# A residual graph convolution with layer norm: a longer ring for W^T, an earlier start of one block's d, and another order of the last batch

**Profile.** One profiled execution on the slowest core, in us unless ns is written; L12 is line 12 of the kernel. 1 busy time (PEld: TensorE's weight loads), 2 busy tenths in 40 slices (PEclk: granted clock), 3 DMA queues, 4 the chain that ended last, 5 costly groups with the idle time before them and its releaser, 6 DMA issues.

```text
span 468.1 us, 7545 instructions
## 1 busy us (share of the span) xinstructions
PE 387.9 (83%) x2128; PEld 192.5 (41%) x2128; DVE 401.2 (86%) x1158; ACT 262.7 (56%) x1027; POOL 0.7 (0%) x6
## 2 busy tenths in 40 slices
PE   3945986998798997988888997988888997988980
PEld 1943532554334542443434542553334542443420
DVE  1798799899998999989998989898998999986264
ACT  2956531553638636674648635674648636674733
POOL 0000000000000000000000000000000000000000
PEclk9999899999899999998999998999999999999995
DMA  7999899997998899999999899998999899981011
GB/s 267 412 400 396 318 351 404 350 379 255 409 397 339 293 389 406 348 356 321 368 381 336 315 402 366 356 376 324 398 374 341 304 402 407 341 318 47 0 46 45
DMA packets 58071, 152.54 MB, mean 326 GB/s; under 512 B 6576, under 2 KB 12720, under 8 KB 57904
## 3 DMA queue, kind: packets, MB, share of 16 engines
q1 hardware_dynamic: 55728, 144.20, 81.4%
q10 hardware_dynamic: 2304, 7.87, 4.9%
HBM read 147.85 MB, written 4.19 MB: 325 GB/s over the span
## 4 chain that ended last, share of the span: by engine, by line
DVE 45%; PE 24%; DMA 19%; issue 5%; ACT 4%; SPq 1%; ACTq 0%; DVEq 0%
DMA L<-in_adj_t_dram 19%; DVE K L301 17%; DVE K L308 16%; PE acc L252 14%; PE psM L239 9%; DVE xz L353 5%; ACT low L459 2%; DVE xz L358 2%; DVE xs L345 1%; PE psY L262 1%; ACT psY L476 1%; DVE nwt L317 1%; DVE inv L314 1%; ACT psY L502 1%; DVE deg L333 1%
## 5 line engine op out<-in xcount | busy, mean ns | idle before, releaser
L252 PE MATMUL acc<-K,xs 128*64 128x512 f32 x640 | 186.0, 609 | 11.4 <-issue 9.8
L301 DVE TENSOR_TENSOR K<-K,L 128x1024 f32<-128x1024 f32 (+4 forms) x192 | 174.2, 908 | 21.0 <-DMA L<-in_adj_t_dram 20.3
L308 DVE SCALAR_TENSOR_TENSOR K<-K,A 128x1024 f32<-128x1024 f32 (+4 forms) x192 | 173.3, 906 | 0.0
L459 ACT ACTIVATE low<-psM 128x512 f32<-128x512 f32 x192 | 112.9, 596 | 67.0 <-PE psM L239 64.3
L252 PE MATMUL acc<-low,xs 128*64 128x512 f32 x384 | 126.1, 625 | 26.4 <-DVE xs L345 26.4
L239 PE MATMUL psM<-ident,K 128*128 128x128 f32 x960 | 125.3, 280 | 20.9 <-DVE K L308 19.4
L239 PEld LDWEIGHTS psM<-ident,K 128*128 128x128 f32 x960 | 105.1, 142 | 84.7 <-DVE K L308 47.1
L459 ACT ACTIVATE K<-psM 128x128 f32<-128x128 f32 (+2 forms) x96 | 35.8, 381 | 94.0 <-PE psM L239 93.8
L252 PEld LDWEIGHTS acc<-K,xs 128*64 128x64 f32 x640 | 48.3, 138 | 71.4 <-issue 69.0
L252 PEld LDWEIGHTS acc<-low,xs 128*64 128x64 f32 x384 | 32.5, 141 | 87.8 <-issue 52.8
L488 ACT ACTIVATE xz<-xz,shift,rstd 128x64 f32<-128x64 f32 x96 | 41.6, 433 | 0.0
(11 more groups left out here) (40 smaller groups left out, 141.7 us busy)
## 6 DMA issues: line engine op xcount, KB each, us to landing
K<-in_adj_dram SPq DMA_DIRECT2D x40, 448.0 KB, 6.0
L<-in_adj_t_dram SPq DMA_DIRECT2D x40, 448.0 KB, 5.9
K<-in_adj_dram SPq DMA_DIRECT2D x32, 512.0 KB, 5.9
L<-in_adj_t_dram SPq DMA_DIRECT2D x32, 512.0 KB, 4.5
K<-in_adj_dram SPq DMA_DIRECT2D x40, 384.0 KB, 5.7
L<-in_adj_t_dram SPq DMA_DIRECT2D x40, 384.0 KB, 5.7
K<-in_adj_dram SPq DMA_DIRECT2D x40, 320.0 KB, 6.3
L<-in_adj_t_dram SPq DMA_DIRECT2D x40, 320.0 KB, 5.9
```

The source lines that it names most:

```text
L252: last = nc.tensor.matmul(acc[h * C:(h + 1) * C, m * SQ:(m + 1) * SQ], xs[:, I * S + r, :], moving(I, 2 * m + h, r), start=(I == 0 and r = ...
L301: nc.vector.tensor_tensor(row_piece(p), row_piece(p), ring_piece(b * NP + p), ALU.add).then_inc(sum_done, 1)
L308: nc.vector.scalar_tensor_tensor(row_piece(p), row_piece(p), 1.0, a_piece(p), ALU.mult, ALU.mult, accum_out=part[:, t, k:k + 1]).then_inc( ...
L459: nc.scalar.activation(to, psM[:, g % S, 0:n * P], ACT.Copy, accum_out=part[:, J * S + c, 2 + I:3 + I]).then_inc(k_low, 1)
```

**Starting point.**

- time, median of 3 runs: 470.17 us (467.11 to 473.38)
- the profiled execution: 469.86 us, span 468.1 us
- busy: PE, VectorE, ScalarE: 387.9, 401.2, 262.7 us
- DMA: 152.54 MB, mean 326 GB/s
- chain that ended last: VectorE 45%, PE 24%, DMA 19%, issue 5%, ScalarE 4%

**Task.**

```python
def _L0_gnn_ref(x, W, U, w_scale):          # W = adj: (8, 2048, 2048), U: (2048, 16), x: (8, 2048, 64)
    Ws = 0.5 * (W + jnp.swapaxes(W, -1, -2))
    A = jax.nn.sigmoid(U @ U.T)
    K = Ws * A[None, :, :]
    deg = jnp.maximum(K.sum(axis=-1), EPS)
    d = jax.lax.rsqrt(deg)
    K = K * d[:, :, None] * d[:, None, :]
    return w_scale * jnp.einsum('bnm,bmc->bnc', K, x)

x = _layernorm(x + _L0_gnn_ref(x, adj, L0_gnn_U, L0_gnn_w_scale), axis=-1)
```

**Modification.** Half of y (m = 1) is drained into the second half of xs instead of a buffer of its own, and the ring takes the 512 columns: 3808 instead of 3296. Block 1's d is begun behind piece 16 instead of 18, and its root moves from ScalarE's ninth to its sixth mirrored chunk of the block. In batch 0, piece 0 is multiplied before piece 1 is added, and x is loaded after the 21st sigmoid instead of the 5th. In the last batch the turns of blocks 2 and 3 run by halves of y. Its layer norm's first half is normalised on ScalarE, the second half by both engines, and ScalarE drains the second half of y behind the first half's normalising.

```diff
--- before.py
+++ after.py
@@ -39,7 +39,7 @@
 
 
 
-    RING = 3296
+    RING = 3808
     RING_AT, RING_FREE, held = [], [], []
     for g in range(B * NP):
         n = PIECES[g % NP][3] - PIECES[g % NP][2]
@@ -67,7 +67,12 @@
              for I in range(S)]
     NTURNS = 2 * NT
 
+
+    LAST_TURNS = [(I, r, m) for m in range(2) for I in (2, 3) for r in range(S)]
+
     def turn_at(b, I, r, m):
+        if b == B - 1 and I >= 2:
+            return b * NTURNS + 4 * S + LAST_TURNS.index((I, r, m))
         return b * NTURNS + I * 2 * S + TURNS[I].index((r, m))
 
 
@@ -81,7 +86,7 @@
 
 
     CHAIN = [("scale", I, k) for I in range(S) for k in range(7)]
-    SCALE_AT = {0: (0, 10), 1: (0, 18), 2: (1, 0), 3: (1, 3)}
+    SCALE_AT = {0: (0, 10), 1: (0, 16), 2: (1, 0), 3: (1, 3)}
     RESIDUAL_AT = 16
     NORM_AT = 7
 
@@ -109,7 +114,8 @@
         UT = low[2, 1][:, :, :].rearrange("p r q -> p (r q)")
         xz = sb("xz", [P, 3, NT, C])
         xs = sb("xs", [P, NT, C])
-        yT = sb("yT", [P, 2, SQ])
+
+        yT = [sb("yT0", [P, SQ])[:, :], xs[:, NT // 2:, :].rearrange("p t c -> p (t c)")]
         ident = sb("ident", [P, P])
         PART = 2 + S
         part = sb("part", [P, NT, PART])
@@ -192,6 +198,7 @@
         shift_ready = sem("shift_ready")
         norm_done = sem("norm_done")
         last_done = sem("last_done")
+        act_last_done = sem("act_last_done")
         halves = (slice(0, NT // 2), slice(NT // 2, NT))
 
         block = ctx.enter_context(nc.Block())
@@ -210,13 +217,14 @@
                     if RING_FREE[g]:
                         sp.wait_ge(sum_done, RING_FREE[g])
                     sp.dma_start(ring_piece(g), packed(adj_t, b, p)).then_inc(piece_in[p], 16)
-            for h in range(2):
-                sp.wait_ge(last_done, h + 1)
-                sp.dma_start(out[B - 1, :, h * NT * C // 2:(h + 1) * NT * C // 2],
-                             xz[:, (B - 1) % 3, halves[h], :].rearrange("p t c -> p (t c)")).then_inc(
+            for done, count, first, end in ((act_last_done, 1, 0, NT // 2), (last_done, 1, NT // 2, 3 * NT // 4),
+                                            (act_last_done, 2, 3 * NT // 4, NT)):
+                sp.wait_ge(done, count)
+                sp.dma_start(out[B - 1, :, first * C:end * C],
+                             xz[:, (B - 1) % 3, first:end, :].rearrange("p t c -> p (t c)")).then_inc(
                                  out_done[(B - 1) % 2], 16)
             for b in (B - 2, B - 1):
-                sp.wait_ge(out_done[b % 2], 16 * (b // 2 + 1) + 16 * (b == B - 1))
+                sp.wait_ge(out_done[b % 2], 16 * (b // 2 + 1) + 32 * (b == B - 1))
 
         @block.tensor
         def _(pe):
@@ -260,13 +268,13 @@
                     pe.wait_ge(zsq_ready, b)
                 for q in range(S):
                     last = nc.tensor.transpose(psY[:, m * SQ + q * P:m * SQ + (q + 1) * P],
-                                               yT[:, m, q * P:(q + 1) * P], ident[:, :])
+                                               yT[m][:, q * P:(q + 1) * P], ident[:, :])
                 last.then_inc(y_ready, 1)
 
             def stage(b, I):
                 chunks = [(b, I, J, c) for J, c in CHUNKS[I]] if b < B else []
                 bt, It = (b, I - 1) if I else (b - 1, S - 1)
-                turns = [(bt, It, r, m) for r, m in TURNS[It]] if bt >= 0 else []
+                turns = [(bt, It, r, m) for r, m in TURNS[It]] if bt >= 0 and (bt < B - 1 or It < 2) else []
                 ys = [(b - 1, 0), (b - 1, 1)] if b else []
                 for kind, n in STAGES[I]:
                     for _ in range(n):
@@ -284,9 +292,9 @@
             for b in range(B):
                 for I in range(S):
                     stage(b, I)
-            for n, (r, m) in enumerate(TURNS[S - 1]):
-                product(B - 1, S - 1, r, m)
-                if n == S + 1:
+            for n, (I, r, m) in enumerate(LAST_TURNS):
+                product(B - 1, I, r, m)
+                if n == 2 * S + 1:
                     transpose_y(B - 1, 0)
             transpose_y(B - 1, 1)
 
@@ -401,9 +409,11 @@
                 for k in range(4):
                     rsqrt_step(k, 1, var[:, cols], zsum[:, cols], rstd[:, cols], cols, rstd_ready, ln_step, 3 * n)
                 dve.wait_ge(rstd_ready, n + 1)
-                for t in range(NT // 2 * h, NT // 2 * (h + 1)):
-                    last = normalise_tile(B - 1, t)
-                last.then_inc(last_done, 1)
+                nc.vector.tensor_tensor(shift[:, cols], nmean[:, cols], rstd[:, cols], ALU.mult).then_inc(shift_ready, 1)
+                if h:
+                    for t in range(NT // 2, 3 * NT // 4):
+                        last = normalise_tile(B - 1, t)
+                    last.then_inc(last_done, 1)
 
             def extra(b, p, half):
 
@@ -425,9 +435,13 @@
                 sum_piece(b, 0)
                 for p in range(NP):
                     extra(b, p, 0)
+                    first = b == 0 and p == 0
+                    if first:
+                        times_a(b, p)
                     if p + 1 < NP:
                         sum_piece(b, p + 1)
-                    times_a(b, p)
+                    if not first:
+                        times_a(b, p)
                     extra(b, p, 1)
             for k in range(7):
                 scale_step(B - 1, 2, k)
@@ -463,7 +476,7 @@
                 act.wait_ge(product_done, turn_at(b, S - 1, S - 1, m) + 1)
                 if b:
                     act.wait_ge(y_ready, 2 * (b - 1) + m + 1)
-                nc.scalar.copy(yT[:, m, :], acc[:, m * SQ:(m + 1) * SQ]).then_inc(yT_ready, 1)
+                nc.scalar.copy(yT[m], acc[:, m * SQ:(m + 1) * SQ]).then_inc(yT_ready, 1)
 
             def root_of_deg(b, I):
                 cols = slice(I * S, (I + 1) * S)
@@ -503,6 +516,13 @@
                                                 bias=nmean[:, t:t + 1], accum_out=zsq[:, t:t + 1])
                 last.then_inc(zsq_ready, 1)
 
+            def last_normalise(h, first, end):
+                act.wait_ge(shift_ready, B - 1 + h)
+                for t in range(first, end):
+                    last = nc.scalar.activation(xz[:, (B - 1) % 3, t, :], xz[:, (B - 1) % 3, t, :], ACT.Identity,
+                                                bias=shift[:, t:t + 1], scale=rstd[:, t:t + 1])
+                last.then_inc(act_last_done, 1)
+
             def last_root(h):
                 cols, n = halves[h], B - 1 + h
                 act.wait_ge(var_ready, n + 1)
@@ -520,7 +540,7 @@
             act.dma_start(wsc[:, :], w_scale.partition_broadcast(P)).then_inc(s_in, 16)
             for k in range(NO):
                 sigmoid(k)
-                if k == S:
+                if k == 20:
                     load_x(0)
             act.wait_ge(part_zero, 1)
             for b in range(B):
@@ -542,7 +562,7 @@
                     mirror(b, 1, J, c)
                     if b >= 2:
                         normalise(b - 2, CHUNK_BASE[1] + n)
-                    if n == 8:
+                    if n == 5:
                         root_of_deg(b, 1)
 
                 for n, (J, c) in enumerate(CHUNKS[2]):
@@ -566,12 +586,14 @@
                     load_x(b + 1)
             root_of_var(B - 2)
             store(B - 2)
-            for m in range(2):
-                drain_y(B - 1, m)
-            for h in range(2):
-                last_squares(h)
-            for h in range(2):
-                last_root(h)
+            drain_y(B - 1, 0)
+            last_squares(0)
+            last_root(0)
+            last_normalise(0, 0, NT // 2)
+            drain_y(B - 1, 1)
+            last_squares(1)
+            last_root(1)
+            last_normalise(1, 3 * NT // 4, NT)
 
         @block.gpsimd
         def _(pool):
```

**Outcome.** New time over old: 1.0114, so slower.

The changed kernel takes 475.6 us (474.8 to 478.0) against 470.3 before: ratio 1.0114, 95% interval 1.0066 to 1.0162. It is slower by 1.1%, 5.4 us. The forecast was 468 us, within 461 to 474.

A forecast was written before the change was run, and what follows sets the result against it. The prediction took VectorE to bound the kernel, with PE and the transfers a little behind. From 470.2 us it took 7 for ring and batch 0, added 4 for block 1's wait and 0.7 for the tail: about 468 us, range 461 to 474.

The forecast's parts named there:

- VectorE bounds the kernel, and the change can win only its idle time: Whole kernel: VectorE is busy 401 of 468 us, so only its idle time and the tail can be won.
- Ring and batch 0: VectorE's waits for W^T: longer ring saves 0.7 us a batch, 5 in all; batch 0's new order 2 more.
- The wait at block 1's sums: VectorE behind piece 16 waits 1.4 us for ScalarE's last diagonal copy; net cost 0.5 to 1 us a batch, some 4.
- The credit for an earlier xs: In return for block 1's early d, xs comes a net 1 us earlier, of the 2 us PE waits for it.
- Where the ring takes one wait away, it waits longer here: At block 1's sums VectorE waits longer by the 1.5 us the ring frees, since PE and ScalarE set this point.
- The tail: Behind the last piece: the end moves about 1.7 us later, less 1 us of earlier products, so +0.7 us.
- The order on ScalarE that the forecast named: Last batch: ScalarE drains y's second half behind the first's squares and normalising, near 458.5 us instead of 453.58.
- the first half's earliness: Last batch: y's first half comes 4 us earlier, but VectorE is normalising the batch before until 449.9 us.
- The 1 us of earlier products: Last batch: products come 1 us earlier, taken off the 1.7 us by which the end moves later.
- Splitting the last normalising over two engines: Very end of the last batch: 4 tiles on each engine instead of the last 5.1 us.
- The strongest way to the other side: Waits for W^T vanish and d's earlier start closes PE's gap: 12 us from ring, 2 from batch 0, giving 457 us.
- slower case: Whole kernel: the forecast gave slower a chance of 0.04, within 2% 0.86, and faster by over 2% 0.1.

**Why the prediction was wrong.**

The main cause of the slower time is where VectorE asks for block 1's column sums, the first step of that block's d. Behind piece 16 it has to stand 2.9 to 3.1 us in six of the eight batches for ScalarE's copy of the block's last diagonal chunk. In the changed kernel its waits at such sums are 23.6 us, against 5.8 before. With the ring, batch 0's new order and the early d together, but the last batch as before, the kernel took 471.9 us; without the early d it took 463.2. So the early d costs 8.7 us, and the last batch's new order about 4 us more (3.7 to 4.8, by two pairs of kernels). Together they overrun the 8.5 us that ring and batch 0 gain.

Point by point:

- **VectorE bounds the kernel, and the change can win only its idle time: right in the main.** Its busy time is 401.2 us before and 397.8 after, and the batches changed by its waits. But in the chain that ended last TensorE rose from 24% to 34% while the transfers fell from 19% to 7%.
- **Ring and batch 0, forecast at 7 us: right in kind, somewhat small.** Alone they took 463.2 us against 471.7 for the kernel before, 8.5 us (ratio 0.984). The waits for W^T fell from 20.3 to 7.5 us, of which 5.3 us came back as waits for roots and for the transposed y. Between 66 and 430 us they fell from 13.3 to 1.3: I had counted on less than half of them, because the transfers were 0.96 to 0.97 busy. That share did not forbid it: with the long ring it stays at 0.97 between 66 and 400 us, but moves 367 instead of 361 GB/s.
- **The wait at block 1's sums: the mechanism was right, its price was the failed step.** The forecast read 1.4 us of waiting, said that the 1.5 us which the ring frees would be waited here too, and this is what a batch shows, 2.9 to 3.1 us. Then it charged only 0.5 to 1 us a batch, 4 us in all, since xs was to come 1 us earlier. The measured price is 8.7 us, and it lies in four batches, which took 53.5 us each with the early d and 51.4 without. The forecast had not looked at what stands behind the sums in VectorE's order: the residual of the batch before (the transposed y times its factor, added to x). Its input was ready at about 202.6 us in either kernel; without the early d it started at 202.77, with it at 204.82. Between kernels that differ in this alone, VectorE waits 17.2 us more for the copies and gets back 8.9 us of other waits. The credit for an earlier xs did not show: TensorE's wait for xs grew, from 20.2 to 31.7 us. VectorE, the busiest engine, was made to stand so that TensorE could start sooner, and TensorE waited longer.
- **"Where the ring takes one wait away, it waits longer here": true for that spot, and misleading as a sum.** It made the two look like one wait that changes place. With the short ring and the early d the kernel took 483.1 us against 471.4: both waits in full, 22.3 us for W^T and 20.8 for the copies. Ring and batch 0 together are worth some 11 us with the early d (483.1 to 471.9, on two chips whose kernels before took 471.4 and 471.7) and 8.5 without it. Why the early d costs 11.7 us beside the short ring and 8.7 beside the long one was not isolated.
- **The tail, forecast at +0.7 us: wrong by 3.6 us.** From block 3's column sums to the end it took 32.9 us instead of 28.6. The order on ScalarE that the forecast named, the second half of y drained behind the first half's normalising, was a true cause: with that drain moved ahead the stretch fell by 3.7 us, though only in a kernel in which a second blockage was gone. That one the forecast overlooked; it lies earlier in ScalarE's order. There the store of the batch before waits for VectorE's normalising until 451.0 us, and behind it stands the drain of the first half, whose products were done at about 447. TensorE stood 3.5 us at the transposition, and its clock fell. With the store behind the drain the stretch is 31.1 us. Both figures are from single executions. The forecast had said that the first half's earliness would be lost on VectorE, and charged nothing for those who had to wait for it. The 1 us of earlier products that it credited did not come: the second half's products ended 14.0 us behind block 3's sums before, 20.4 us after the change, and 13.9 with the store moved.
- **Splitting the last normalising over two engines: worth little.** From the start of rstd, the layer norm's factor, to the end it took 1.83 us (469.30 to 471.13) instead of 2.08 (463.47 to 465.55). ScalarE needs 0.33 us a tile, VectorE 0.24, and the shift is an extra step.

  The Trainium skill, "ScalarE: Activation LUTs", section "What ACT_TABLE_LOAD costs", gives an ACTIVATE 186 ns and 0.833 ns an element, 93 ns more for each per-partition operand, and an overlap of 93 ns back to back: an estimate of 425 ns alone and 332 ns in a row for 64 elements with scale and bias. The trace agrees: 433 ns alone, and eight in 2.76 us.
- **The strongest way to the other side, 457 us with all waits for W^T gone: it didn't come.** The 463.2 us of ring and batch 0 alone are the nearest to it. No slower case was priced, though its main term was already in the text: 1.4 and 1.5 us of waiting at the sums, in six batches, are some 17 us against the 4 charged, and the measured addition is 17.2, of which only 8.9 came back elsewhere.

**What to carry to other kernels.**

Don't let the bounding engine ask for another engine's result at the first moment at which its own part is done; ask when the other has surely delivered, and check with the waits of that other engine whether the earlier answer is used at all. Look also at what stands behind the request in the bounding engine's order: here the residual was ready and waited 2.2 us behind it. When a change lengthens a buffer, read the bounding engine's next wait again with the freed time taken off: it arrives earlier at everything, and a place that was just in time becomes a stall. And on an engine whose order is fixed, a store or a normalising that waits blocks all that stands behind it: in a tail, put first what another engine waits for, and expect that a second blockage shows its price only once the first is gone.

**What the hardware showed that was not expected.**

- TensorE's clock fell in the changed kernel's tail. After 3.47 us without an instruction the granted clock between 453 and 458 us was 0.50, the lower level of 1.2 GHz; the four transpositions took 1.12 us instead of 0.66, and the products that followed 1.06 us each instead of 0.59. With the store moved there was no such gap, and the clock was 1.00 between 449 and 454.5 us; but after 5.98 us of idling the second transpositions again took 1.11 us at 0.50. A gap of 1.73 us left them at 0.66 us. The length of a gap alone did not decide: behind two gaps of 2.80 us in the changed kernel, both at a wait for xs, the clock was 0.50 the first time and 1.00 the second (the last two rows of the first fence). The windows' rows of the changed kernel, and of the one with the store moved:

```profile
440.00:447.00 7.00, 7.00 (x34) 2.21 (x32) 2.30 (x12) 6.12 (x37) 0.00 (x0) 1.00 0.00 0
453.00:458.00 5.00, 5.00 (x13) 1.49 (x14) 1.90 (x18) 2.76 (x16) 0.00 (x0) 0.50 0.03 9
...
230.00:233.00 3.00, 3.00 (x10) 0.75 (x8) 2.97 (x7) 3.00 (x20) 0.00 (x0) 0.50 1.03 412
283.00:286.00 3.00, 3.00 (x16) 1.01 (x14) 2.96 (x7) 2.94 (x18) 0.00 (x0) 1.00 1.02 411
```

```profile
449.00:454.50 5.50, 5.50 (x27) 1.70 (x25) 3.92 (x27) 1.52 (x9) 0.00 (x0) 1.00 0.24 97
460.50:461.80 1.30, 1.11 (x4) 0.71 (x4) 0.06 (x1) 0.03 (x1) 0.00 (x0) 0.50 0.52 202
```

  The Trainium skill, "TensorE: Matmul & The Clock Gate", section "What's actually happening", has the array at 1.2 GHz when it has been idle and 2.4 GHz when busy; by that rule the trace agrees, 0.50 behind the gaps of 3.47 and 5.98 us and 1.00 in the busy stretches; which of two gaps of 2.80 us brings the lower level is not told by these traces.

- A DMA share near 0.97 did not mean that transfers were the limit. Between 66 and 400 us the share was 0.96 with the short ring at 361 GB/s and 0.97 with the long one at 367 GB/s, and the waits for W^T between 66 and 430 us went from 13.3 to 1.3 us.
